# Unread TensorE matmuls in the weight quantisation and in every feed-forward tile of a four-part transformer kernel

### What is the reference?

```python
def act_quant(x):
    scale = 127.0 / jnp.clip(jnp.max(jnp.abs(x), axis=-1, keepdims=True), 1e-05)
    q = jnp.clip(jnp.round(x * scale), -128.0, 127.0) / scale
    return x + jax.lax.stop_gradient(q - x)
def weight_quant(w):
    scale = 1.0 / jnp.clip(jnp.mean(jnp.abs(w)), 1e-05)
    q = jnp.clip(jnp.round(w * scale), -1.0, 1.0) / scale
    return w + jax.lax.stop_gradient(q - w)
def bitlinear(x, w, b):
    xq = act_quant(rmsnorm(x))
    wq = weight_quant(w)
    return jnp.einsum('bsd,fd->bsf', xq, wq) + b
h = bitlinear(x, w1, b1)          # 256 -> 1024
h = jax.nn.gelu(h, approximate=False)
return bitlinear(h, w2, b2)       # 1024 -> 256
```

### What does the change do?

PE gets matmuls whose product nobody reads, each into a PSUM bank of its own: 30 after `tot` in the quantisation block (behind a wait for the scales), and in each body of the feed-forward six behind `hp` and four behind `t2p`: 30 + 18 x 6 + 16 x 4 = 202 in all, each 128 rows deep and 512 columns long in bf16. No wait, transfer or instruction of another engine is added or moved.

```diff
+            unread = c.enter_context(nc.psum_tensor("q_unread", [P, 512], F32))
...
                 def _(pe):
                     pe.wait_ge(sum_ready, 1)
                     pe.matmul(tot[:, :], ones_f[:, :], asum, start=True, stop=True).then_inc(tot_ready, 1)
+                    pe.wait_ge(mw_ready, 1)
+                    for _ in range(30):
+                        pe.matmul(unread[:, :], identb[:, :], identb[:, :].unsqueeze(1).broadcast_to([P, 4, P]), start=True, stop=True)
...
+            unread = c.enter_context(nc.psum_tensor("f_unread", [P, 512], F32))
...
                 def _(pe):
+                    def keep_running(k):
+                        for _ in range(k):
+                            pe.matmul(unread[:, :], identb[:, :], w1q[:, 0, 0:512], start=True, stop=True)
+
                     def body(j, u, first, second, third):
...
                             last.then_inc(h_ready, 1)
+                        keep_running(6)
                         if second:
                             v = 1 - u
                             pe.wait_ge(q2_ready, j)
                             for f in range(NF0):
                                 last = pe.transpose(t2p[:, f, :], q2b[:, v, f * P:(f + 1) * P], identb[:, :])
                             last.then_inc(t2_ready, 1)
+                            keep_running(4)
                             pe.wait_ge(q2t_ready, j)
```

### What did one profiled run look like?

How to read it: one execution, slowest core, us unless ns; L and a number is a source line. 1 busy time by engine, 2 the same in 40 slices (tenths; PEclk the granted TensorE clock), 3 DMA queues, 4 the chain that set the end, 5 groups by cost and what they waited for, 6 DMA issues and landing times. The chain is left out here.

```text
span 718.9 us, 13417 instructions
## 1 busy us (share of the span) xinstructions
PE 476.2 (66%) x4288; PEld 352.2 (49%) x4288; DVE 443.0 (62%) x1134; ACT 253.4 (35%) x656; POOL 358.5 (50%) x428
## 2 busy tenths in 40 slices
PE   2979999500455555542555653169999999999940
PEld 2747777400122222221444543167888788878820
DVE  4234787775788898975667676435455445545427
ACT  0335555200433333334553521034334434443400
POOL 4347788538256666666322656613433443444320
PEclk9999999755555555555775675579999999999975
DMA  7919688840011111111000111231111111111019
GB/s 243 161 59 304 227 289 275 285 155 0 1 58 58 58 58 58 58 59 47 29 16 29 45 45 59 89 119 39 48 59 46 47 53 55 47 46 40 30 51 329
DMA packets 55309, 67.81 MB, mean 94 GB/s; under 512 B 21744, under 2 KB 38256, under 8 KB 55120
## 3 DMA queue, kind: packets, MB, share of 16 engines
q1 hardware_dynamic: 48048, 53.31, 24.0%
q0 software_dynamic: 3408, 9.34, 3.7%
q10 hardware_dynamic: 3792, 4.38, 1.8%
HBM read 38.54 MB, written 28.48 MB: 93 GB/s over the span
## 5 line engine op out<-in xcount | busy, mean ns | idle before, releaser
L1536 ACT ACTIVATE region<-ehp,aux 128x128 f32<-128x128 f32 x312 | 88.9, 368 | 117.6 <-PE ehp L1479 117.6
L1551 POOL CAST vaug<-region 128x512 bf16<-128x512 f32 x78 | 47.9, 614 | 133.7 <-ACT region L1536 133.7
L1479 PE MATMUL ehp<-aux,w1hi 128*128 128x128 bf16 x1248 | 110.8, 221 | 0.5 <-DVE aux L1581 0.5
L1479 PE MATMUL ehp<-aux,w1lo 128*128 128x128 bf16 x624 | 108.4, 221 | 0.0
L1492 PE MATMUL eyp<-w2pair,vaug 128*128 x312 | 105.3, 379 | 0.0
L1479 PEld LDWEIGHTS ehp<-aux,w1hi 128*128 x1248 | 98.7, 99 | 5.5 <-DVE aux L1581 0.7
L1495 PE MATMUL eyp<-w2pair,vaug 128*128 x312 | 78.7, 273 | 0.0
L1595 DVE TENSOR_TENSOR aux<-eyp,wstage 128x256 f32<-128x256 f32 x39 | 16.6, 425 | 74.1 <-PE eyp L1492 74.1
L1479 PEld LDWEIGHTS ehp<-aux,w1lo 128*128 x624 | 61.7, 99 | 0.0
L1588 DVE TENSOR_TENSOR vaug<-region,vaug 128x512 bf16<-128x512 f32 x78 | 50.2, 684 | 1.0 <-POOL vaug L1551 1.0
L591 ACT ACTIVATE w2pair<-argp,w2pair 128x128 f32<-128x128 f32 x128 | 36.4, 367 | 37.9 <-PE argp L525 37.9
(11 more groups left out here) (268 smaller groups left out, 1121.6 us busy)
## 6 DMA issues: line engine op xcount, KB each, us to landing
wstage<-in_wall SPq DMA_DIRECT2D x64, 256.0 KB, 2.7
row_buf<-aux SPq DMA_DIRECT2D x5, 1935.0 KB, 9.2
row_buf<-aux SPq DMA_DIRECT2D x3, 2322.0 KB, 9.9
aux<-row_buf SPq DMA_DIRECT2D x39, 129.0 KB, 2.1
x_all<-in_x SPq DMA_DIRECT2D x4, 512.0 KB, 8.7
w2pair<-in_ctxT ACTq DMA_DIRECT2D x2, 1024.0 KB, 11.4
vaug<-in_ctx SPq DMA_DIRECT2D x16, 128.0 KB, 4.0
aux<-in_ctxT SPq DMA_DIRECT2D x8, 256.0 KB, 2.7
```

The source lines that it names most:

```text
L1479: last = pe.matmul(hp[:, j % 2, f, :], w1(cc * NF + f, part), xT[:, j % 2, cc, xpart, :], start=(cc == 0 and n == 0), stop=(cc == NC - 1 a ...
L1536: last = act.activation(hf[:, j % 2, f * BLK:(f + 1) * BLK], hp[:, j % 2, f, :], ACT.Gelu, bias=b1T[:, bass.ds(e * NF + f, 1)])
L1551: pool.tensor_copy(hhi[:, j % 3, n], hf[:, j % 2, n]).then_inc(hi_done, 1)
```

### How fast was the old version?

| | us |
|---|---|
| median of 3 runs | 720.91 (720.3 to 721.1) |
| the profiled execution | 720.72 |
| its span, first to last instruction | 718.9 |
| PE busy in the span | 476.2 (66%) |
| DVE busy in the span | 443.0 (62%) |
| POOL busy in the span | 358.5 (50%) |
| ACT busy in the span | 253.4 (35%) |
| quantisation block | about 146 to 178 |
| feed-forward block | about 178 to 331 |
| mean granted TensorE clock (share of full speed) | 0.778 |

### What was expected?

ACT and PE's half-clock chain was taken to bound each feed-forward tile, with DVE second. Gains of 3.9 us in the middle tiles and 1.2 in front, sum 5.1, took 720.7 to 715.6, stated as 715.5; range 709 to 720.

### Did it help?

New time over old: 0.9868, so faster.

The changed kernel takes 710.57 us (median of 4, 709.78 to 713.43), the kernel before 720.61 beside it; the ratio is 0.9868, 95% interval 0.9851 to 0.9886.

A forecast was written before the change was run, and what follows sets the result against it.

The forecast's parts named there:

- the holding case: Rival: in the feed-forward the clock stays up and every tile takes DVE's 8.34 us; 710.0 us, chance 0.26.
- the likeliest case: Feed-forward clock alternates, falling around `t2p` and rising in or behind `hp`; 715.5 us, own range 712 to 718, chance 0.47.
- What bounds the kernel: Feed-forward tile: ACT and PE's half-clock `yp`, `tqp`, `hp` set 9.01 us on average; DVE is next at 8.34.
- Costs of the added work: Unread matmuls in quantisation, behind `hp`, behind `t2p` and at the block's end: small possible delays, each taken as 0.
- Does the clock stay up: Feed-forward: expected alternation, down around `t2p` in many tiles, up again in or behind `hp`; mean clock 0.7 to 0.9.
- one tile in three with the full delay: Middle feed-forward tiles: one in three takes 9.45 us, the others 8.34, a mean period of 8.71.
- The term of 3.9 us for the middle tiles: Gain over 13 middle feed-forward tiles, their period falling from 9.01 to 8.71 us.
- Front and end: Waits of 0.64 and 1.10 in tiles 1 and 2: gain taken as 1.2 us; block's end taken as 0.
- DVE takes the gain: Rival: in the feed-forward DVE's work slides under POOL's and takes 8.99 us a tile; 719 to 720.5, chance 0.13.
- In the way: Rival: at half clock `yp` waits 0.4 us a tile for the four behind `t2p`; 725.9 us, chance 0.06.

The follow-up runs named there:

- e1: The change without its 30 matmuls in the quantisation block, against the kernel before: 710.69 us, ratio 0.986.
- e2: The kernel before plus only the 30 matmuls in the quantisation block, none in the feed-forward: 719.85 us, ratio 1.000.
- e12: The change itself, run again against the kernel before: 712.80 us, ratio 0.989.
- e7: The change with 68 instead of 30 matmuls in the quantisation block and ten more ahead of the first `tqp`, against the kernel before: 711.99 us, ratio 0.988.
- e5: The change without the 30, each unread feed-forward matmul replaced by four unread transposes of 128 columns, against the kernel before: 712.20 us, ratio 0.988.
- e6: The change without the 30 and with ten instead of six matmuls behind `hp`, against the kernel before: 711.74 us, ratio 0.987.
- e4: The kernel before plus only the four matmuls behind `t2p` in each feed-forward body: 713.21 us, ratio 0.988.

### Why was the prediction right, and where its size was off?

Direction and mechanism were right, and the wide range holds the result, by its low end, which was set for the holding case. The number itself was not right: the forecast gain was 5.1 us and the measured one 10.0, outside the likeliest case's own range.

- **What bounds the kernel.** Right. The chain through ACT and PE's `yp`, `tqp`, `hp` set the tile, and DVE was next: 8.34 forecast from one tile without a wait, 8.33 to 8.35 measured in 13 of 13.
- **Costs of the added work.** Right at nothing: the 30 end at 170.80, POOL's rounding at 180.06, and e1 and e2 show no cost; with the six and the four every middle tile kept DVE's period; the last six lie beside the block's end. The earlier trace rows give 0.23 us for each of the ten, not 0.22, which moves none of this. DVE's reads of `hp` stayed at 1.28 while PE wrote beside them.
- **Does the clock stay up.** Right that it alternates: the mean is 0.92 in the change, above the 0.7 to 0.9 named, and it fell in five of the 13 middle tiles, twice in `t2p` and three times in the four behind it, though PE had paused for no more than 2.1 us ahead of any of the five. So the rival in which the clock holds fell, though its time came true.
- **The step that was mis-sized** is "one tile in three with the full delay". In the change 0 of 13 middle tiles paid, in e1 0, and in e12, e7 and e5 1 each. All five falls of the change slowed `yp`, some of them `tqp`, and were over before `hp`, whose end came 0.6 to 1.0 us later than in the other tiles; the slack, 1.0, covered that just so. Only a fall that also reached `hp` paid. That none did in this profile is in part luck: e12, the same kernel, had one. I had the slack and its price right: a tile with `yp`, `tqp` and `hp` at half clock waited 0.81 (0.8 forecast), and cost 1.1 with the tile behind it (9.45 against 8.34 forecast), though as 9.02 and 8.77, not in one tile. The term of 3.9 us for the middle tiles was 8.7 (7.5 in e12), the number of the holding case, by another way than that rival's: not because the clock held, but because DVE did not need it to. e6, where the clock did hold, takes the same time.
- **Front and end.** Front, to the third L933: 1.2 forecast, 1.1 measured. End: 0 forecast, 0.2 measured.
- **DVE takes the gain.** Fell. From L933 to the end of L930 DVE took 8.21 to 8.23 us in every middle tile, not 8.87. A longer one came only behind a late `hp` (8.64 in e12). The change made DVE's work shorter (100.81 after 103.86), not longer.
- **In the way.** It occurs (e4, less than 0.2 us in the tile shown), and does not decide.

### What carries over to other kernels?

Price a faster engine by the next bound, and compare the slack that bound leaves with the cost of each relapse: here 1.0 us of slack swallowed most falls of the clock, so holding it at 1.00 (e6) was worth nothing that could be measured. Unread matmuls pay where a stage waits for TensorE at half clock inside a chain, and pay nothing in front of a pause (e2). And when one engine gets faster, look at the end of the stage again: work of an uninvolved engine that was hidden there (POOL's last pieces) may be the new last word.

### What did the runs show that was not expected?

Unread bf16 transposes held the granted clock about as well as matmuls of as many columns did: 0.91 over the middle tiles in e5, 0.89 in e12, 0.92 in the change and 0.95 in e1. Six behind `hp` and four behind `t2p` are no sum: alone they bring 6.6 and 7.0 us, together 9.8. And the part of the program that no edit touched differs by up to 4.9 us from profile to profile (531.3 to 536.2), half as much as the change is worth; differences of 1 or 2 us between kernels can't be read from single executions here.
